# GpSimd's addition of the attention result waits for the end of the second normalisation: one decoder layer on eight cores

## The chip, the cores and the metric

The kernel runs on one Trainium2 chip, on eight cores at once. Each core handles one of the eight sequences of the batch by itself; the cores exchange nothing. The metric is the device time of the slowest core in microseconds (us). Five engines of a core matter here: TensorE (PE) multiplies matrices, VectorE (DVE) and ScalarE (ACT) work element by element, GpSimd (POOL) does small element-wise jobs on the side, and SyncE (SP) issues the transfers.

## The reference

For one sequence, with `x` of 512 tokens by 256 channels, three blocks follow one another. The change lies inside the first:

```
h = layer_norm(x, norm1_g, norm1_b)
q, k, v = split(h @ qkv_w.T);  q, k = elu(q) + 1, elu(k) + 1      # linear attention, 16 heads
attn = (q @ (k.T @ v)) / (q . sum(k) + 1e-6)
x1 = x + attn @ proj_w.T + proj_b                                # residual
h = layer_norm(x1, norm2_g, norm2_b)                             # second normalisation
h = gelu(h @ fc1_w.T + fc1_b) @ fc2_w.T + fc2_b                  # MLP, 1024 hidden
xa = layernorm(x + (x1 + h))                                     # end of block 1
xb = layernorm(xa + self_and_cross_attention(xa, ctx))           # block 2
out = layernorm(xb + ternary_ffn(xb))                            # block 3
```

## The kernel before

The 512 tokens are four tiles of 128 tokens (`NT = 4`), held as `[128 partitions, 4, 256]` in float32, and they are handled in two halves of two tiles (`TT = 2`). Every engine has its own instruction stream, written out by hand in program order; semaphores alone tie the streams together. There is no scheduler and no planner.

Around the change the streams are these.

VectorE: `add_residual("proj", ...)` (L1165) writes a half of `X1` from PSUM, `stats(2, ...)` (L1095 to L1099) takes its mean and variance, and this is done for both halves. Then `norm(2, X1, XN, ...)` (L1104) writes the four normalised tiles, one instruction for each, and each raises `norm_ready[2]` by one. Behind them stand four small copies (L1176), a tiny addition (L1177), the two sums over the absolute values of the 1024x256 weights `w1` and `w2` (L1182, two instructions of 2048 elements per partition), the splitting of the context keys into three bf16 parts (L142 to L148), and the quantising of the weights (L1187 to L1194).

GpSimd: `rstd(2, u)` (L429) raises variance to the power -0.5 for each half, which `norm(2, ...)` needs. Then come two additions (L456), one for each half: `XF` (which is `x + fc2_b`) becomes `XF + X1`. The next to read `XF` is VectorE's `add_residual("fc2", ...)` (also L1165), after the MLP, behind `xx_ready`; SyncE also waits once for `xx_ready`, in order to fill rows of a buffer of block 2.

TensorE: `turn_half("h2T", 2, u, ...)` (L671) transposes the normalised tiles as they come (a wait on `norm_ready[2]` for each tile), ScalarE's `normed_half` (L509) applies gain and bias and writes them to `HTR`, and `fc1(0)` (L767, 32 matmuls) starts when the first half is in `HTR`; but it stands behind the transposes of the second half in TensorE's stream. Between `fc1(0)` and `fc1(1)` stands one matmul (L780) that adds VectorE's two weight sums over the partitions and waits for both (`wsum_ready`). Then `fc1(1)` (L767) and `fc2` (L688) follow.

All buffers of this stage are parts of one large tile, so the profile calls them all `ARENA`.

Of the kernel before, what the change touches and what calls it, by code (L numbers as in the profile page):

```python
# [19 lines left out]
NT = S // P  # L20
# [118 lines left out]
def split_on(eng, src, rest, parts, done, M):  # L139

    count = M * SPLIT_STEPS
    eng.tensor_copy(parts[:, 0, :], src).then_inc(done, 1)  # L142
    eng.wait_ge(done, count + 1)
    eng.tensor_tensor(rest, src, parts[:, 0, :], ALU.subtract).then_inc(done, 1)
    eng.wait_ge(done, count + 2)
    eng.tensor_copy(parts[:, 1, :], rest).then_inc(done, 1)
    eng.wait_ge(done, count + 3)
    eng.tensor_tensor(parts[:, 2, :], rest, parts[:, 1, :], ALU.subtract).then_inc(done, 1)  # L148
# [8 lines left out]
def build(nc, x, ctxT, qkvT, projT, fc1T, fc2T, wB, wpT, w1T, w2T, vec, rows, const, fill, out):  # L157
    with ExitStack() as ctx:
# [114 lines left out]
        norm_ready = {n: sem(f"norm_ready{n}") for n in LN}  # L273
# [141 lines left out]
        @block.gpsimd  # L415
        def _(pool):
            pool.memset(IDLE[:, :], 0.0).then_inc(idle_set, 1)
            pool.wait_ge(idle_set, 1)
            pool.memset(HALFP[:, :], -0.5).then_inc(pool_setup, 1)
            pool.memset(RND[:, :], ROUND).then_inc(pool_setup, 1)  # L420
            pool.memset(ONES[:, :], 1.0).then_inc(pool_setup, 1)
            pool.memset(VT[:, :, :, P:P + 1], 1.0).then_inc(pool_setup, 1)
            pool.wait_ge(pool_setup, 4)

            def rstd(n, u, k):

                pool.wait_ge(var_ready[n], u + 1)
                cols = slice(u * k, (u + 1) * k)
                pool.tensor_tensor(RS[n][:, cols], VE[n][:, cols], HALFP[:, 0:k], ALU.pow).then_inc(rstd_ready[n], 1)  # L429

            def add_rows(dst, src, r):
                bias = ROWS[:, r:r + C].rearrange("p (a c) -> p a c", a=1).broadcast_to([P, NT, C])
                return pool.tensor_tensor(dst[:, :, :], src[:, :, :], bias, ALU.add)

            for u in range(2):
                rstd(1, u, TT)
            pool.wait_ge(rows_loaded, 16)
            for u in range(2):
                pool.wait_ge(x_loaded[u], 16)
            add_rows(XB, X, R_PROJ).then_inc(xb_ready, 1)  # L440
            add_rows(XF, X, R_FC2).then_inc(xf_ready, 1)


            for n, ap in enumerate((NRM[:, :, :], *(v[:, :, :, D:VA] for v in (*VS, *CVS)))):
                if n:
                    pool.wait_ge(mem_setup, n)
                pool.memset(ap, 1.0).then_inc(mem_setup, 1)
            pool.wait_ge(mem_setup, 5)
            for u in range(2):
                rstd(2, u, TT)  # L450
            pool.wait_ge(xf_ready, 1)
            for u in range(2):

                pool.wait_ge(freed["proj"], u + 1)
                tiles = slice(2 * u, 2 * u + 2)
                pool.tensor_tensor(XF[:, tiles, :], XF[:, tiles, :], X1[:, tiles, :], ALU.add).then_inc(xx_ready, 1)  # L456

            pool.wait_ge(xx_ready, 2)
            for u in range(2):
                rstd(3, u, TT)  # L460

            pool.wait_ge(norm_ready[3], NT)
            add_rows(Z, XA, R_WP).then_inc(z_ready, 1)

            pool.wait_ge(sqk_ready, 2)
            for r in range(NR // 2):
                pool.wait_ge(keys_stacked[0][r], 16 * BLK)
            pool.wait_ge(scores_ready, 2 * (TURN_JOBS[0][0][("flag",)] + 1))
            split_on(pool, CKF[:, :], CKF[:, :], CKSPL, split_ready["ck"], 1)
            for u in range(2):  # L470
                rstd(4, u, TT)

            for i, m in enumerate(PE_CONV):
                for k in range(3):
                    if i or k:
                        pool.wait_ge(taps_set, 3 * i + k)
                    else:
                        pool.wait_ge(rstd_ready[4], 2)
                    pool.tensor_scalar(TAPS[i][:, k, :], ident, vcol(V_CW + k * HT + m), None, ALU.mult).then_inc(taps_set, 1)

            for t in range(NT):
                pool.wait_ge(scl_ready, t + 1)
                pool.tensor_tensor(ISC[2][:, t:t + 1], ISC[2][:, t:t + 1], ISW[:, 1:2], ALU.mult).then_inc(isw_ready, 1)
            for t in range(NT):
                rstd(5, t, 1)
# [3 lines left out]
        def _(act):  # L489
# [102 lines left out]
            for M in range(NHALF):  # L592
                for c in range(NCH):
                    _, rows, _, _, w, heads, per = CHUNKS[c]
                    n = M * NCH + c
                    act.wait_ge(scores_ready, n + 1)
                    if n >= NPB:
                        act.wait_ge(probs_used, n + 1 - NPB)
                    act.activation(in_chunk(PB[n % NPB], rows, 0, w, len(heads), per),  # L599
                                   in_chunk(ps, rows, (n % 2) * 2 * BANK, w, len(heads), per), ACT.Exp).then_inc(exp_done, 1)  # L600
# [905 lines left out]
```

## Time and profile before

| | |
|---|---|
| time, median of 3 runs | 297.99 us (297.61 to 298.75) |
| the profiled execution: time | 298.87 us |
| its span, slowest core (core 2) | 296.6 us |
| spans of the eight cores | 291.3 to 296.6 us |
| TensorE busy | 260.6 us (88%) |
| VectorE busy | 166.3 us (56%) |
| ScalarE busy | 178.8 us (60%) |
| GpSimd busy | 35.9 us (12%) |

The time is 2.3 us more than the span of the slowest core: the start and the end of the program lie outside the span. "Busy" is the time in which an instruction of an engine runs, or stands at the head of the engine held up by something other than a semaphore. "Granted clock" is the share of full speed that TensorE's clock was given in a stretch. Times at the start of a row are microseconds from the start of that core's span, and each core has its own zero.

### The profile page before, as it was taken

Reading aid. Unit: us, or ns where it says so; the run is one execution under the profiler, and the core shown is the slowest. Engines: PE = TensorE matmul, PEld = TensorE weight load, DVE = VectorE, ACT = ScalarE, POOL = GpSimd, SP = SyncE. Lnnn points to the kernel's source line nnn. Section 1 sums busy time; section 2 is a strip of 40 time slices with the busy share of each in tenths; the row PEclk is TensorE's granted clock in tenths of the full one; section 3 lists DMA queues with packets and bytes.
Section 4 is the critical chain, followed back from the end, with each engine's and each line's share of the span. In section 5 each row is a group of like instructions: output and inputs, shape, how many; then the busy total and the mean of one; then the engine's idle time right before and its main releaser. Section 6 shows DMA issues by size and latency. Waiting matters only on the chain.

```text
span 296.6 us, 4107 instructions; the slowest of 8 cores (291.3 to 296.6 us)
## 1 busy us (share of the span) xinstructions
PE 260.6 (88%) x1536; PEld 130.5 (44%) x1536; DVE 166.3 (56%) x391; ACT 178.8 (60%) x219; POOL 35.9 (12%) x48
## 2 busy tenths in 40 slices
PE   0699979999998999999999899999999996199482
PEld 0485768888744232232224323333222444155372
DVE  3144499953358865778611222577751126769786
ACT  2232348430546678788897688788889780336571
POOL 2240050000300008400000000000000000720012
PEclk9998899988999999999999999999999997789879
DMA  7999400930014730070007060000000000000002
GB/s 170 300 326 292 125 1 3 241 96 0 1 42 108 192 88 3 0 165 5 0 6 166 21 177 23 0 0 3 0 0 6 0 3 0 0 0 0 0 2 72
DMA packets 13424, 19.56 MB, mean 66 GB/s; under 512 B 1740, under 2 KB 10444, under 8 KB 13388
## 3 DMA queue, kind: packets, MB, share of 16 engines
q1 hardware_dynamic: 13400, 19.25, 23.4%
q8 instruction: 14, 0.23, 0.4%
q14 instruction: 10, 0.08, 0.1%
HBM read 9.03 MB, written 0.52 MB: 32 GB/s over the span
## 4 chain that ended last, share of the span: by engine, by line
PE 72%; DVE 13%; issue 5%; ACT 4%; DMA 4%; SPq 2%; POOL 1%; POOLq 0%; DVEq 0%; ACTq 0%
PE ps L868 19%; PE ps L900 19%; PE ps L688 9%; PE ps L767 5%; DMA ARENA<-in_qkvT 3%; PE ps L934 3%; PE ps L710 2%; DVE ARENA L1410 2%; PE ps L804 2%; DVE ARENA L1104 2%; SPq L322 2%; ACT ARENA L599 1%; PE ps L680 1%; PE ps L1051 1%; DVE ST L1095 1%
## 5 line engine op out<-in xcount | busy, mean ns | idle before, releaser
L599 ACT ACTIVATE ARENA<-ps 128x1024 f32<-128x1024 f32 (+3 forms) x128 | 121.8, 995 | 28.5 <-PE ps L868 23.0
L868 PE MATMUL ps<-ARENA,CKS 99*128 99x512 bf16 (+1 forms) x208 | 61.3, 383 | 3.4 <-ACT ARENA L599 2.1
L900 PE MATMUL ps<-ARENA,CVS 128*17 128x512 f32 (+1 forms) x416 | 54.7, 598 | 0.0
L868 PEld LDWEIGHTS ps<-ARENA,CKS 99*128 99x128 bf16 (+1 forms) x208 | 14.9, 99 | 56.0 <-ACT ARENA L599 40.9
L429 POOL TENSOR_TENSOR RS<-VE,HALFP 128x2 f32<-128x2 f32 (+1 forms) x12 | 8.8, 734 | 195.5 <-DVE VE L1099 195.5
L688 PE MATMUL ps<-ARENA 128*128 128x256 f32 x112 | 29.4, 430 | 3.1 <-DMA ARENA<-in_qkvT 2.6
L1324 DVE TENSOR_REDUCE ARENA<-ps 128x1 f32<-128x512 f32 (+3 forms) x64 | 29.1, 486 | 1.4
L688 PEld LDWEIGHTS ps<-ARENA 128*128 128x128 f32 x112 | 24.4, 220 | 7.9 <-DMA ARENA<-in_qkvT 3.0
L1322 DVE TENSOR_TENSOR ps<-ps,CON 128x128 f32<-128x128 f32 x64 | 16.5, 292 | 12.8 <-PE ps L934 12.8
L1270 DVE COPY ARENA<-ps 128x512 f32<-128x512 f32 x8 | 5.5, 690 | 25.8 <-PE ps L900 25.8
L900 PEld LDWEIGHTS ps<-ARENA,CVS 128*17 128x17 f32 (+1 forms) x416 | 6.9, 95 | 21.2 <-issue 19.5
L767 PE MATMUL ps<-ARENA 128*128 128x256 f32 x64 | 14.8, 391 | 0.0
L868 PE MATMUL ps<-ARENA,KS 99*128 99x512 bf16 (+3 forms) x64 | 14.6, 302 | 0.1
L934 PE MATMUL ps<-KS,ARENA 96*128 96x512 bf16 (+3 forms) x64 | 13.3, 299 | 0.2 <-DVE ARENA L1324 0.2
L767 PEld LDWEIGHTS ps<-ARENA 128*128 128x128 f32 x64 | 12.3, 195 | 1.7
L871 PE MATMUL ps<-MTB,IDB 128*128 128x128 bf16 x64 | 12.2, 220 | 0.0
L671 PE MATMUL ps<-CON,ARENA 128*128 128x128 f32 x16 | 3.7, 366 | 9.1 <-DVE ARENA L1104 9.1
L868 PEld LDWEIGHTS ps<-ARENA,KS 99*128 99x128 bf16 x64 | 6.1, 98 | 12.3 <-ACT ARENA L599 6.2
L804 PE MATMUL ps<-XT,WX 128*128 128x512 f32 x24 | 11.3, 600 | 0.2 <-ACT XT L575 0.2
L900 PE MATMUL ps<-ARENA,VS 128*17 128x512 f32 (+3 forms) x128 | 10.8, 436 | 0.0
L1276 DVE RECIPROCAL ARENA<-ps 128x16 f32<-128x16 f32 x8 | 2.1, 257 | 15.0 <-PE ps L908 15.0
L1095 DVE BATCH_NORM_STATS2 ST<-ARENA 128x6 f32<-128x256 f32 x20 | 7.7, 420 | 4.7 <-DMA ARENA<-in_x 4.4
(159 smaller groups left out, 342.8 us busy)
## 6 DMA issues: line engine op xcount, KB each, us to landing
CKS<-CKSPL SPq DMA_DIRECT2D x24, 200.1 KB, 4.0
ARENA<-ARENA SPq DMA_DIRECT2D x24, 128.0 KB, 2.6
KS<-ARENA SPq DMA_DIRECT2D x12, 128.0 KB, 2.4
ARENA<-in_fc1T SPq DMA_DIRECT2D x1, 1024.0 KB, 10.5
ARENA<-in_fc2T SPq DMA_DIRECT2D x1, 1024.0 KB, 14.6
ARENA<-in_w1T SPq DMA_DIRECT2D x1, 1024.0 KB, 17.0
ARENA<-in_w2T SPq DMA_DIRECT2D x1, 1024.0 KB, 16.4
WX<-in_wB SPq DMA_DIRECT2D x2, 512.0 KB, 14.0
```

Of the source, the lines that this page charges most:

```text
L429: pool.tensor_tensor(RS[n][:, cols], VE[n][:, cols], HALFP[:, 0:k], ALU.pow).then_inc(rstd_ready[n], 1)
L599: act.activation(in_chunk(PB[n % NPB], rows, 0, w, len(heads), per), in_chunk(ps, rows, (n % 2) * 2 * BANK, w, len(heads), per), ACT.Exp). ...
L688: last = pe.matmul(dst[:, t * C:(t + 1) * C], src[:, c, tok:tok + P], w[:, c, w0:w0 + C], start=(c == 0), stop=(c == tiles - 1))
L767: last = pe.matmul(bank(B_FC1[j], m % 2 * TOK, (m % 2 + 1) * TOK), F1W[:, c, m * P:(m + 1) * P], HTR[:, c, u * TOK:(u + 1) * TOK], start=( ...
L804: last = pe.matmul(dst, WX[:, M, w + k, :], XT[:, k, :], start=(k == 0), stop=(k == KC - 1))
L868: last = pe.matmul(ps[0:rows, dst:dst + w], k[0:SROWS, h, t * P:t * P + rows], q[0:SROWS, h, q0:S], start=True, stop=c < NCROSS)
L871: last = pe.matmul(ps[:, dst:dst + P], IDB[:, :], MTB[:, :], start=False, stop=True)
L900: last = pe.matmul(acc[32 * j:32 * j + VA, q0:S], v[0:rows, t, h, :], PB[n % NPB][0:rows, src:src + w], start=t == 0, stop=t == tiles - 1)
L934: last = pe.matmul(dst[:, col:col + w], QS[0:KROWS, h, i * P:(i + 1) * P], KS[0:KROWS, h, 0:w], start=True, stop=True)
L1095: link(dve.bn_stats(ST[n][:, t, :], src[:, t, :]), t == tiles[-1])
L1322: link(dve.tensor_tensor(tile, tile, CON[:, K_MS:K_MS + P], ALU.add), m == len(SELF_MAX[n]) - 1)
L1324: last = dve.tensor_reduce(MX[:, h * NT + i:h * NT + i + 1], src[:, col:col + (i + 1) * P], AX.X, ALU.max)
```

## The change

GpSimd gets one more wait, ahead of its two additions: it does not start them before all four tiles of the second normalisation are written. Nothing is added, removed or put in another order on any engine, and no transfer changes.

```diff
             for u in range(2):
                 rstd(2, u, TT)
             pool.wait_ge(xf_ready, 1)
+            pool.wait_ge(norm_ready[2], NT)
             for u in range(2):
 
                 pool.wait_ge(freed["proj"], u + 1)
                 tiles = slice(2 * u, 2 * u + 2)
                 pool.tensor_tensor(XF[:, tiles, :], XF[:, tiles, :], X1[:, tiles, :], ALU.add).then_inc(xx_ready, 1)
```

## Rows read from the trace of the kernel before

**Rows 1.** The page: engines by busy time, and the chain that ended last.

```profile
PE 260.6 (88%) x1536; PEld 130.5 (44%) x1536; DVE 166.3 (56%) x391; ACT 178.8 (60%) x219; POOL 35.9 (12%) x48
PE 72%; DVE 13%; issue 5%; ACT 4%; DMA 4%; SPq 2%; POOL 1%; POOLq 0%; DVEq 0%; ACTq 0%
```

**Rows 2.** Cores: span, mean granted TensorE clock.

```profile
core 2: 296.6 us, clock 0.951
core 3: 296.1 us, clock 0.947
core 4: 295.3 us, clock 0.951
```

**Rows 3.** Chain that ended last, core 2, 36 to 60 us: start, length, what.

```profile
41.17 0.80 POOL RS L429
41.97 0.03 issue
42.00 2.63 DVE ARENA L1104 x2
44.63 0.04 issue
44.67 0.44 PE ps L671 x2
45.11 6.91 PE ps L767 x32
52.02 0.12 PE ps L780 x2
52.14 7.57 PE ps L767 x32
```

**Rows 4.** Timeline of all engines, core 2, 41.9 to 52.5 us: start, length.

```profile
41.93 2.54 POOL L456 TENSOR_TENSOR ARENA<-ARENA 128x512 f32<-128x512 f32 x2
42.27 1.02 ACT L509 ACTIVATE ARENA<-ps,VEC 128x256 f32<-128x256 f32 x2
43.40 0.44 PE L671 MATMUL ps<-CON,ARENA 128*128 128x128 f32 x2 [0.95 <-DVE ARENA L1104]
44.54 0.21 DVE L1176 CAST IDB<-CON 128x128 bf16<-128x128 f32 x1
44.67 0.44 PE L671 MATMUL ps<-CON,ARENA 128*128 128x128 f32 x2 [0.84 <-DVE ARENA L1104]
44.81 0.17 DVE L1176 CAST HSB<-CON 128x32 bf16<-128x32 f32 x1
44.95 7.07 PE L767 MATMUL ps<-ARENA 128*128 128x256 f32 x32
45.05 4.47 DVE L1182 TENSOR_REDUCE WS<-ARENA 128x1 f32<-128x2048 f32 x2
51.86 0.28 PE L780 MATMUL ps<-WS,ONES 128*128 128x2 f32 x2
```

**Rows 5.** Instructions of L1104 at 42 to 45 us, shortest/median/longest in ns.

```profile
L1104 DVE TENSOR_SCALAR ARENA<-ARENA,MV,RS x2: 1343/1348/1353, 42.0 to 43.3; 128x256 f32<-128x256 f32 x2
```

**Rows 6.** Timeline of VectorE, core 2: the first half's tiles, and after fc1.

```profile
41.00 0.73 DVE L1104 TENSOR_SCALAR ARENA<-ARENA,MV,RS 128x256 f32<-128x256 f32 x2
68.22 0.69 DVE L1165 TENSOR_TENSOR ARENA<-ps,ARENA 128x512 f32<-128x512 f32 x1 [5.08 <-PE ps L688]
```

**Rows 7.** Stretches, core 2: length, busy time by engine, PE clock, DMA.

```profile
44.00:56.00 12.00, 11.33 (x55) 10.04 (x56) 11.83 (x15) 7.98 (x15) 0.47 (x1) 1.00 0.34 83
57.00:71.00 14.00, 14.00 (x55) 11.87 (x54) 7.86 (x11) 3.17 (x6) 0.68 (x1) 0.81 0.34 95
72.00:94.00 22.00, 20.38 (x99) 13.21 (x99) 10.18 (x26) 10.10 (x16) 3.06 (x2) 1.00 0.14 38
```

**Rows 8.** Stretch and timeline of core 4 in the same stage.

```profile
44.00:48.00 4.00, 4.00 (x12) 3.29 (x13) 4.00 (x7) 3.38 (x4) 0.00 (x0) 0.57 0.00 0
44.36 8.65 PE L767 MATMUL ps<-ARENA 128*128 128x256 f32 x32
```

## The prediction

> **What bounds the kernel now.** I read the page first: TensorE is busy 88% of the span and holds 72% of the chain that ended last, while GpSimd is busy 12% and holds 1% [rows 1]. So GpSimd's own time buys nothing; it matters only through what it does to another engine. Next come the cores: core 2 has the longest span, with core 3 half a microsecond below it [rows 2]; both are on the same die, and I follow core 2.
>
> Then the chain at the place of the change. The reader should see one piece that is too long for what it is: two VectorE instructions of L1104, the last two tiles of the second normalisation, stand in the chain with 2.63 us [rows 3]. The same two-tile piece of the first half took 0.73 us a microsecond earlier [rows 6]. The instructions are alike, 128x256 float32 each. The timeline gives what differs: GpSimd's two additions run from 41.93 to 44.47, and the two slow tiles from 42.00 to 44.63 [rows 3, 4]. Taken singly the tiles took 1343 and 1353 ns [rows 5], and one addition takes 2.54/2 = 1.27 us. So each tile lasts as long as one addition and a little more: each is held up by one addition and then runs. That is a port that the two engines take in turn, read from lengths alone; no semaphore ties the two.
>
> TensorE feels this directly. It waited 0.95 us for the first of the tiles and 0.84 us for the second, and the 32 matmuls of fc1(0) then start at 44.95 [rows 4]. From there the chain is TensorE without a gap: 6.91, 0.12 and 7.57 us [rows 3], then 14.00 busy of 14 us and 20.38 of 22 [rows 7]. A start that is earlier here should therefore be passed on to what follows.
>
> **The change part by part.** It adds one wait on GpSimd, with no instruction of its own. Behind it stand the two additions, and behind those the work for the third normalisation. The first on VectorE to need them is L1165 at 68.22 [rows 6]. SyncE waits for them too, but behind a wait for the quantised weights, which VectorE makes only after the weight sums, whose end is 45.05 + 4.47 = 49.52 [rows 4]. The additions would end near 45.4 (below), some 23 us before that, so their lateness costs nothing; if this cover were gone, each microsecond would cost one.
>
> Step 1, the tiles. The third tile starts at 42.00 as now, since it waits for L429, which is unchanged. Unhindered, the two tiles take 0.73 us and end at 42.73 in place of 44.63: 1.90 us earlier.
>
> Step 2, what TensorE makes of it. Its two transposes of the fourth tile can start at 42.73 + 0.04 = 42.77 (0.04 is the step from the tile to the transposes now, 44.63 to 44.67, rows 3) and fc1(0) starts 44.95 - 44.67 = 0.28 later, at 43.05. But fc1(0) also needs the first half in HTR, and ScalarE writes that from 42.27 to 43.29 [rows 4]. It was hidden before and is late next. So fc1(0) starts at 43.29 + 0.04 = 43.33, and the gain is 44.95 - 43.33 = **1.62 us**, of the 1.90 that the tiles gain. The upper bound of this step is 1.90.
>
> Step 3, where the port wait goes. The additions now start at 42.73 + about 0.1 and last 2.54 us, so until 45.38. In this time VectorE has its four small copies and a tiny addition, which took 45.05 - 44.54 = 0.51 us together [rows 4]. The first goes through ahead of GpSimd; two of the following ones are held, as the tiles were. The rest of that list from HSB on takes 45.05 - 44.81 = 0.24 us, so the weight sums start at about 45.38 + 0.24 = 45.62, in place of 45.05. They last 4.47 us and end at 50.09. TensorE's L780 waits for them: it came at 51.86 and comes now at 51.86 - 1.62 = 50.24. The cover was 51.86 - 49.52 = 2.34 us and shrinks to 0.15. Cost taken: **0**. If all five small instructions came behind the additions, the sums would end at 45.38 + 0.51 + 4.47 = 50.36, which costs 0.12 us. This is the thinnest cover of the forecast.
>
> Do the weight sums themselves collide with GpSimd? No row of before shows this pair. From below the cost is nothing, as the additions end before the sums start; from above it is one addition, 1.27 us, less the 0.15. I take the lower end, since the order on VectorE puts the small instructions first. The Trainium skill, "SBUF — State Buffer", on the two separate sides of SBUF, says that VectorE shares one pair of ports with GpSimd and needs it only for instructions in a two-port mode or with two SBUF inputs; by that rule these sums (one input) would not collide at all, and no run here shows it yet.
>
> Step 4, behind the sums. All of VectorE's splitting and quantising moves 0.57 us later (45.62 - 45.05), while TensorE comes 1.62 us earlier to fc2. VectorE had 5.08 us of idle time before 68.22 [rows 6], and 5.08 - 0.57 - 1.62 = 2.89 us stay. Cost: 0.
>
> Step 5, the clock. From 57 to 71 us core 2 was granted 0.81, a level between 1.2 and 2.4 GHz, with full clock on both sides [rows 7], in the middle of unbroken matmuls. If this stretch moves with the work, it costs what it costs now. If it begins 1.62 us earlier and ends when it did, that is 0.19 x 1.62 = 0.31 us more. The Trainium skill, "TensorE: Matmul & The Clock Gate", on the peak-current limiter (Part 1), says that a die whose cores run dense matmuls together is taken to 13/16 of the clock and held there while the load lasts. Here the level of 0.81 agrees, but the trace does not agree on the end: the clock was back at 1.00 from 72 on, with TensorE still busy. By the rule the sum would lose at most those 0.31 us. I take 0, by the rows.
>
> Sum: 1.62 - 0 - 0 - 0 = 1.62 us. The profiled execution took 298.87 us, so 297.25; it lies 0.88 us above the median of 297.99, and the same step from the median gives 297.99 - 1.62 = 296.37, which I round to **296.4 us** (0.5% faster; a measurement of this kernel can tell about 0.5%, or 1.5 us, from no change).
>
> **The rivals.**
>
> A. The forecast: the tiles run free, ScalarE bounds the gain at 1.62 us, and it is passed on. Its own range is 295.9 to 296.9 (1.90 gained at most; 1.62 - 0.31 - 0.12 = 1.19 at least, and 0.1 us for rounding). Chance 0.65.
>
> B. More is gained, through the clock. On core 4 TensorE had the same two waits, and there the granted clock was 0.57 from 44 to 48, mostly its lower level, 1.2 GHz; fc1(0) took 8.65 us against 7.07 on core 2 [rows 4, 8]. So the short pauses can cost 1.58 us more, on one core or another. If the slowest core is hit by this in some runs of before, closing the pauses wins up to 1.62 + 1.58 = 3.20 us: 294.8. For it: it is in this trace. Against it: core 2, the slowest, was not hit, and core 4, which was, had a span of 295.3 us, still 1.3 below [rows 2]. The skill's page named above says in Part 1 that the idle clock is half of the busy one and that activity releases it, which by itself would make such pauses costly. Chance 0.15.
>
> C. The gain is given back before the end: a later wait, on a transfer or on another engine, ends when it did before, or the low clock stretch takes it. Result 297.4 to 298.2, near 297.9. For it: between 72 and 94 TensorE was idle for 22 - 20.38 = 1.62 us [rows 7] (by chance the size of the gain), and a fixed wait could hide there. Against it: those waits follow TensorE's own results. Chance 0.13.
>
> D. Slower: the low clock stretch grows. With the pauses gone, die 0 gets less rest ahead of it. The gain is used up when the stretch at 0.81 is 1.62/0.19 = 8.5 us longer than the 14 us shown, and the kernel is 0.5% slower when it is (1.62 + 1.5)/0.19 = 16.4 us longer: 299.5. For it: the stretch lies right behind. Against it: it ended by itself inside dense work. Chance 0.04.
>
> E. The change does nothing: the tiles would be slow for another reason than the additions, and stay at 1.35 us: 298.0. Only the agreement of two lengths speaks against it, but it fits both tiles. Chance 0.03.
>
> **How the numbers follow.** A lies across the edge of 0.5% (296.5): I give two thirds of it to faster, 0.43, and B wholly, 0.15, so 0.58. Slower by over 0.5% has D, 0.04. The rest is the same, 0.38. The range reaches from most of B to half of C: 294.9 to 297.7, and leaves out D, E and the ends.
>
> **What would show it.** On every core the tiles of L1104 at 42 us take 0.73 us a pair, and TensorE waits under 0.5 us at L671 and L767. The additions of L456 (one line lower now) start right after the tiles. The small copies take over 1 us singly at two places, and the weight sums start about 0.6 us later. L780 starts without a wait, or with one under 0.2 us. fc1(0) starts 1.6 us earlier, and so does the first matmul of block 2. Wrong would be: weight sums that are themselves over 3 us long, a wait at L780 of a microsecond, or a start of block 2 at its old time.

## The result, and the profile after

Over 27 runs of each kernel on the same chip the changed kernel took 297.48 us in the median and the kernel before 298.16 us. The ratio is 0.9953, with a 95% interval from 0.9935 to 0.9971; it compares fast runs alone, and so leaves out, among others, two runs of the changed kernel at 319 and 321 us in which one die was granted a lower clock, while the medians, 0.68 us apart, are of all runs. By the ratio the change is worth 1.40 us (0.86 to 1.94); the forecast said 1.62. The gain is clear of noise and lies just below the 0.5% under which I had said that no change could be told: with 27 runs it can, by this interval.

The page of the changed kernel (engines by busy time, and the chain that ended last) hardly differs from [rows 1]. From this view nobody would find the gain.

```profile
PE 261.0 (89%) x1536; PEld 130.5 (44%) x1536; DVE 167.3 (57%) x391; ACT 178.8 (61%) x219; POOL 36.0 (12%) x48
PE 72%; DVE 12%; ACT 5%; issue 5%; DMA 3%; SPq 2%; POOLq 0%; POOL 0%; DVEq 0%; ACTq 0%
```

The place itself does show it. This is the timeline of all engines of core 2 with the change (start, length, engine, line, instruction). Lines behind the new wait are one higher than before: L1105 is the normalisation, L1177 the small copies, L1178 the tiny addition, L1183 the weight sums, L672 the transposes, L768 fc1.

```profile
36.18 0.69 DVE L1166 TENSOR_TENSOR ARENA<-ps,ARENA 128x512 f32<-128x512 f32 x1 [3.29 <-PE ps L689]
...
40.92 0.73 DVE L1105 TENSOR_SCALAR ARENA<-ARENA,MV,RS 128x256 f32<-128x256 f32 x2 [0.27 <-POOL RS L429]
...
41.18 1.02 ACT L510 ACTIVATE ARENA<-ps,VEC 128x256 f32<-128x256 f32 x2
...
41.39 0.76 PE L672 MATMUL ps<-CON,ARENA 128*128 128x128 f32 x4
41.57 0.22 DVE L1177 CAST IDB<-CON 128x128 bf16<-128x128 f32 x1
41.70 0.22 DVE L1177 CAST MTB<-CON 128x128 bf16<-128x128 f32 x1
...
41.79 2.56 POOL L457 TENSOR_TENSOR ARENA<-ARENA 128x512 f32<-128x512 f32 x2 [0.91 <-issue]
41.84 1.29 DVE L1177 CAST HSB<-CON 128x32 bf16<-128x32 f32 x1
...
42.30 7.14 PE L768 MATMUL ps<-ARENA 128*128 128x256 f32 x32 [0.15 <-issue]
43.04 0.17 DVE L1177 CAST HCB<-CON 128x32 bf16<-128x32 f32 x1
43.13 1.24 DVE L1178 TENSOR_TENSOR BV<-VEC 128x2 f32<-128x2 f32 x1
...
44.29 4.47 DVE L1183 TENSOR_REDUCE WS<-ARENA 128x1 f32<-128x2048 f32 x2
...
49.28 0.28 PE L781 MATMUL ps<-WS,ONES 128*128 128x2 f32 x2
```

Read from top to bottom: the two tiles are back at 0.73 us, against 2.62 before; the transposes run as one piece of four; the additions start 0.14 us after the tiles; the hold now falls on two trifles, a copy of 32 columns with 1.29 us (0.17 in [rows 4]) and an addition of two columns with 1.24 us. That core started its work 1.09 us earlier for reasons outside the change (VectorE's first residual addition stands at 36.18, and at 37.27 before), so stages are compared by their distance from that addition:

```profile
37.27 0.69 DVE L1165 TENSOR_TENSOR ARENA<-ps,ARENA 128x512 f32<-128x512 f32 x1 [3.47 <-PE ps L688]
```

To fc1(0) it was 44.95 - 37.27 = 7.68 us and is 42.30 - 36.18 = 6.12: 1.56 us less. On the eight cores the distance was 7.68 to 7.89 and is 6.12 to 6.13. To the first scores of block 2 it was 93.85 - 37.27 = 56.58 and is 91.20 - 36.18 = 55.02, again 1.56 less on this core (1.4 to 1.8 on the other three of its die). Before, and with the change:

```profile
93.85 1.02 PE L868 MATMUL ps<-ARENA,CKS 99*128 99x512 bf16 x4 [1.23 <-issue]
```
```profile
91.20 1.02 PE L869 MATMUL ps<-ARENA,CKS 99*128 99x512 bf16 x4 [1.16 <-issue]
```

The chain that ended last, in order of time (start, length, what), has lost VectorE and GpSimd at this place altogether. It had gone over L429 and L1104 [rows 3] and now stays on TensorE:

```profile
41.14 0.22 PE ps L753 x2
41.36 0.03 issue
41.39 0.76 PE ps L672 x4
42.15 0.15 issue
42.30 7.14 PE ps L768 x32
```

A stretch at 0.81 follows as in [rows 7], with full clock behind it (columns as there):

```profile
55.00:69.00 14.00, 14.00 (x55) 11.88 (x54) 9.80 (x14) 3.05 (x6) 0.70 (x1) 0.81 0.44 114
70.00:92.00 22.00, 20.46 (x100) 13.06 (x99) 10.72 (x27) 10.26 (x17) 3.06 (x2) 1.00 0.16 43
```

### The profile page after: what moved, and what is told of

It is laid out like the page before. It is cut to its first block, busy times and chain, and to the rows that moved or that the text cites. A ratio compares the mean times of both kernels' runs of the same rounds, so it can differ in the third digit from the quotient of the medians.

```text
span 294.2 us, 4107 instructions; the slowest of 8 cores (291.1 to 294.2 us)
## 1 busy us (share of the span) xinstructions
PE 261.0 (89%) x1536; PEld 130.5 (44%) x1536; DVE 167.3 (57%) x391; ACT 178.8 (61%) x219; POOL 36.0 (12%) x48
## 4 chain that ended last, share of the span: by engine, by line
PE 72%; DVE 12%; ACT 5%; issue 5%; DMA 3%; SPq 2%; POOLq 0%; POOL 0%; DVEq 0%; ACTq 0%
PE ps L869 19%; PE ps L901 19%; PE ps L689 10%; PE ps L768 5%; PE ps L935 3%; ACT ARENA L600 2%; PE ps L711 2%; DVE ARENA L1411 2%; PE ps L753 2%; DMA CON<-in_const 2%; PE ps L805 2%; SPq L322 2%; PE ps L681 1%; PE ps L920 1%; DVE ARENA L1427 1%
## 5 line engine op out<-in xcount | busy, mean ns | idle before, releaser
L429 POOL TENSOR_TENSOR RS<-VE,HALFP 128x2 f32<-128x2 f32 (+1 forms) x12 | 8.8, 735 | 192.7 <-DVE VE L1100 192.7
L768 PE MATMUL ps<-ARENA 128*128 128x256 f32 x64 | 14.6, 388 | 0.2 <-issue 0.2
L768 PEld LDWEIGHTS ps<-ARENA 128*128 128x128 f32 x64 | 12.2, 193 | 2.0 <-issue 0.4
L672 PE MATMUL ps<-CON,ARENA 128*128 128x128 f32 x16 | 3.5, 364 | 7.8 <-DMA CON<-in_const 7.8
```

The costliest lines, as they stand in the source:

```text
L768: last = pe.matmul(bank(B_FC1[j], m % 2 * TOK, (m % 2 + 1) * TOK), F1W[:, c, m * P:(m + 1) * P], HTR[:, c, u * TOK:(u + 1) * TOK], start=( ...
```

## The experiments

The chips of the experiments granted their cores other clocks. In most executions on three of the four, some cores kept full clock up to about 240 us and others stood at 0.81 for about 160 us, so that the slowest core says little about the change. Two readings are used instead: distances within the traces, and the mean span of the cores that kept full clock (all with a span under 300 us), over all executions of a kernel and of the kernel before on the same chip. The standard error of such a mean is 0.1 to 0.3 us. As a measure of what no change looks like: the kernel before, run again beside the others, came out at -0.35 us (c_before, 12 cores) and +0.10 us (c_before2, 94 cores). So differences between rows of a few tenths of a us say nothing.

| kernel | to fc1(0), full clock | mean span at full clock (cores) | before, same chip (cores) | difference |
|---|---|---|---|---|
| before (c_before, c_before2) | 7.68 (one core 7.88) | | | |
| changed (c_after) | 6.12 | 288.99 (18) | 291.33 (46) | -2.34 |
| e1_none | 6.12 | 289.37 (30) | 291.47 (56) | -2.10 |
| e2_three | 6.12 | 289.12 (26) | 291.47 (56) | -2.35 |
| e3_four | 6.12 | 289.51 (32) | 291.47 (56) | -1.96 |
| e4_sum | 6.12 | 289.17 (46) | 291.47 (56) | -2.30 |
| e5_short | 6.60 | 289.96 (18) | 291.29 (30) | -1.33 |
| e6_flag | not seen | 288.50 (12) | 291.29 (30) | -2.79 |
| e7_fill | not seen | 291.38 (12) | 291.29 (30) | +0.09 |
| e8_both | 6.12 | 288.45 (38) | 291.33 (46) | -2.88 |
| e9_fill2 | 7.69 | 290.43 (94) | 291.44 (184) | -1.01 |

**No additions at all.** In the changed kernel GpSimd's `tensor_tensor` is replaced by a fill of one column; the residual lacks the attention result. (Left out below: the column's tile, and a wait that keeps the two fills in order.)

```diff
-                pool.tensor_tensor(XF[:, tiles, :], XF[:, tiles, :], X1[:, tiles, :], ALU.add).then_inc(xx_ready, 1)
+                pool.memset(SPARE[:, :], 0.0).then_inc(xx_ready, 1)
```

> The changed kernel with GpSimd's two additions left out of the computation (a one-column fill stands in their place, so the attention result is missing from the first block's residual); everything else and the wait are kept. Theory P (the two engines take a port in turn, and the moved additions are hidden): the small copies are no longer held, the weight sums start 0.5 to 1.0 us earlier than in the changed kernel, fc1(0) starts 6.1 us after VectorE's first residual addition as in the changed kernel (7.7 before), and the time is that of the changed kernel, 0.3 to 0.8% under before. Rival Q (the moved additions still cost something further down): 0.3% or more faster than the changed kernel, so 0.8 to 1.2% under before.

VectorE on a core at full clock:

```profile
39.82 0.74 DVE L1107 TENSOR_SCALAR ARENA<-ARENA,MV,RS 128x256 f32<-128x256 f32 x2 [0.27 <-POOL RS L430]
...
40.74 0.18 DVE L1179 CAST HSB<-CON 128x32 bf16<-128x32 f32 x1
...
40.98 4.47 DVE L1185 TENSOR_REDUCE WS<-ARENA 128x1 f32<-128x2048 f32 x2
```

The sums start 40.98 - 39.82 = 1.16 us after the start of the tiles, against 44.29 - 40.92 = 3.37 with the change: the moved hold costs VectorE 2.2 us, more than the 0.5 to 1.0 I had expected. fc1(0) starts at 6.12 in both. The span of the full-clock cores is not below that of the changed kernel (289.37 and 288.99, each against its own before: -2.10 and -2.34). So the moved additions cost nothing that these means can tell (to about 0.3 us), and the change has about all that removing them could give here. Rival Q, which asked for 0.9 us, falls.

**Wait for three tiles.**

```diff
-            pool.wait_ge(norm_ready[2], NT)
+            pool.wait_ge(norm_ready[2], NT - 1)
```

> The changed kernel with the wait for three of the four normalised tiles in place of four. Theory P, port taken by whoever comes first: the third tile is free (0.41 us); the fourth is ready to start in the same moment as GpSimd, and since VectorE starts it 0.04 us or so after the third while GpSimd needs 0.1 to 0.3 us to wake, the fourth is free too; fc1(0) 6.1 us after the first residual addition and the time is that of the changed kernel. Rival R (GpSimd wins the port when both want it): the fourth tile takes 1.3 us, fc1(0) is 7.0 us after, and half of the gain is gone (0.2% under before).

```profile
39.44 0.73 DVE L1105 TENSOR_SCALAR ARENA<-ARENA,MV,RS 128x256 f32<-128x256 f32 x2 [0.27 <-POOL RS L429]
40.09 1.29 DVE L1177 CAST IDB<-CON 128x128 bf16<-128x128 f32 x1
41.31 1.31 DVE L1177 CAST MTB<-CON 128x128 bf16<-128x128 f32 x1
```
```profile
39.99 2.54 POOL L457 TENSOR_TENSOR ARENA<-ARENA 128x512 f32<-128x512 f32 x2 [0.58 <-issue]
```

GpSimd's additions start at 39.99 here, while the fourth tile runs (the pair ends at 39.44 + 0.73 = 40.17). The tile is not lengthened; the next two copies are held. What has started goes on, and what comes next waits. Rival R falls, and the exact place of the wait turns out not to matter by one tile.

**Twice as much on GpSimd.** Two more additions, written to a tile that is free, ahead of the two.

```diff
             pool.wait_ge(norm_ready[2], NT)
+            for u in range(2):
+                pool.tensor_tensor(XB[:, 2 * u:2 * u + 2, :], XF[:, 2 * u:2 * u + 2, :], X1[:, 2 * u:2 * u + 2, :], ALU.add)
```

> The changed kernel with two more additions of the same size on GpSimd, ahead of its two (they write a sum into a tile that is free then), so that GpSimd is busy for 5.1 us in place of 2.54. Theory P, in the form that the weight sums do not need the shared port: the copy HSB and the tiny addition BV are held by the first two additions as in the changed kernel, the sums start when they do there (4.5 us both together) and run beside the other two, L780 has no wait, and the time is that of the changed kernel. Rival S (every VectorE instruction is held while GpSimd runs): the two sums end 1.3 to 2.5 us later, TensorE waits 0.8 to 2 us at L780, and the time is 0.3 to 0.7% above the changed kernel, about that of before.

VectorE and then GpSimd, same core:

```profile
39.91 1.28 DVE L1179 CAST HSB<-CON 128x32 bf16<-128x32 f32 x1
...
41.19 1.24 DVE L1180 TENSOR_TENSOR BV<-VEC 128x2 f32<-128x2 f32 x1
42.35 4.47 DVE L1185 TENSOR_REDUCE WS<-ARENA 128x1 f32<-128x2048 f32 x2
```
```profile
39.86 2.55 POOL L454 TENSOR_TENSOR ARENA<-ARENA 128x512 f32<-128x512 f32 x2 [0.92 <-DVE ARENA L1107]
42.37 2.51 POOL L459 TENSOR_TENSOR ARENA<-ARENA 128x512 f32<-128x512 f32 x2
```

The sums run from 42.35 beside GpSimd's third and fourth addition and still take 4.47 us, and TensorE reaches the matmul between the two fc1 halves at the same distance (13.10 us) as with the change. This pair was the unknown of the forecast's step 3; its price at that matmul is 0. (The mean span gained 0.4 us less than that of the changed kernel on another chip, with a standard error of about 0.2; the distance to the matmul shows none of it.) Rival S falls. The rule quoted there from the Trainium skill, "SBUF — State Buffer", on the two separate sides, agrees with this run.

**Wait for the first weight sum.**

```diff
-            pool.wait_ge(norm_ready[2], NT)
+            pool.wait_ge(wsum_ready, 1)
```

> The changed kernel with the wait of GpSimd put on the first of the two weight sums in place of the fourth normalised tile. Theory P: no small copy is held (0.2 us each), the sums start 0.9 us earlier than with the change, the first addition runs beside the second sum, and the second addition holds VectorE's copy of the context keys (L142, 0.98 us alone) by 0.3 us or less; fc1(0) is 6.1 us after the first residual addition, and the time is that of the changed kernel within 0.2%. Rival S (sums are held too): the second sum takes 3.5 us in place of 2.27.

```profile
40.40 4.47 DVE L1183 TENSOR_REDUCE WS<-ARENA 128x1 f32<-128x2048 f32 x2
44.79 1.38 DVE L142 CAST CKSPL<-CKF 128x1601 bf16<-128x1601 f32 x1
```

No small copy is held; the sums start 5.90 us after the first residual addition, 2.2 us earlier than with the change, where I had said 0.9; the copy of the keys takes 1.38 in place of 0.98 us, 0.40 us of hold where I had said 0.3. The ratio to before is 0.999 (0.9972 to 1.0009), from cores mostly at 0.81; at full clock it gains 2.30 us like the change. That VectorE gets through 1.8 us earlier brings nothing that can be seen.

**Shorter additions in the kernel before.** The same work in four instructions.

```diff
-                pool.tensor_tensor(XF[:, tiles, :], XF[:, tiles, :], X1[:, tiles, :], ALU.add).then_inc(xx_ready, 1)
+                for t in (2 * u, 2 * u + 1):
+                    add = pool.tensor_tensor(XF[:, t, :], XF[:, t, :], X1[:, t, :], ALU.add)
+                add.then_inc(xx_ready, 1)
```

> The kernel before, with each of GpSimd's two additions cut in two by tiles: four of 128x256 in place of two of 128x512, started as before right after the second variance. Theory P, in which a VectorE instruction is held for what is left of one GpSimd instruction: the third and fourth tile take 0.7 to 0.75 us each in place of 1.35, the pair ends 1.2 us earlier, fc1(0) starts 6.5 us after the first residual addition (7.7 before, 6.1 with the change), and the next small copies are held too; the time is 0.3 to 0.5% under before. Rival T (GpSimd's work as a whole holds VectorE until it is done, or its memory traffic slows it): the pair still ends after 2.6 us, and the time is that of before.

```profile
39.33 2.87 POOL L457 TENSOR_TENSOR ARENA<-ARENA 128x256 f32<-128x256 f32 x4
```
```profile
39.40 1.53 DVE L1106 TENSOR_SCALAR ARENA<-ARENA,MV,RS 128x256 f32<-128x256 f32 x2 [0.27 <-POOL RS L429]
40.85 0.75 DVE L1178 CAST IDB<-CON 128x128 bf16<-128x128 f32 x1
41.52 0.76 DVE L1178 CAST MTB<-CON 128x128 bf16<-128x128 f32 x1
```

This is the plainest evidence for the mechanism. Four VectorE instructions in a row take about 0.76 us each, and four GpSimd instructions of 2.87/4 = 0.72 us run beside them: one holds one. GpSimd's total is longer than before (2.87 against 2.54), and yet the pair of tiles is 1.09 us shorter. fc1(0) starts at 6.60 and full-clock cores gain 1.33 us. Rival T falls.

**The flag.** The changed kernel, with the splitting of the second half's keys also held back. In block 2 VectorE's product of one element stood 1.85 us beside it (before, a row of the chain that ended last: start, length):

```profile
115.19 1.86 DVE PRD L1224
```

```diff
+            pool.wait_ge(flag_ready, 2)
             split_on(pool, CKF[:, :], CKF[:, :], CKSPL, split_ready["ck"], 1)
```

> The changed kernel with the same kind of wait at a second place: GpSimd's splitting of the context keys of the second half in block 2 starts only when VectorE has settled its flag. There VectorE's one-element product (L1224) took 1.85 us before, held by GpSimd's L144. Theory P: it takes 0.15 us, and the jobs behind it come 1.7 us earlier. TensorE was busy 7.80 of 8 us there, so the time is that of the changed kernel within 0.1%. Rival U (the product is on the path that sets the end, as the chain shows it): 0.4 to 0.6% faster than the changed kernel.

With it, shortest/median/longest of the two halves in ns:

```profile
L1226 DVE TENSOR_TENSOR PRD<-PRD x2: 148/148/148, 96.3 to 123.7; 1x1 f32<-1x1 f32 x2
```

The product is down to 0.148 us, so the hold is gone at a second place too. Whether that saves time is another question. The ratio to before is 0.9966 (0.9945 to 0.9988), which does not separate it from the changed kernel's 0.9953 on another chip. The next run puts both changes together.

**Both other places.** The wait for the first weight sum and the wait for the flag.

> The changed kernel with both other places of the wait: the additions behind the first weight sum, the splitting of the keys behind the flag. Theory P: no VectorE instruction in the two places is held by more than 0.4 us; since neither hold was on TensorE's path, the time is that of the changed kernel within 0.15%. Rival U (the hold at the flag costs time): 0.2 to 0.5% under the changed kernel, most on cores at full clock.

The ratio to before is 0.9973 (0.9941 to 1.0004). At full clock its mean is 288.45 us and that of the changed kernel on the same chip 288.99, 0.54 us less with a standard error near 0.2. In the traces I find no stage that is shorter by this much: the distance to the third matmul of the first half's output projection (L919, near 183 us) is 141.28 and 141.96 us on its two full-clock cores, 141.63 to 141.89 with the change. A gain over the changed kernel is suggested, but not shown.

**The kernel before, and the changed one, on the chip of e8_both.**

> The kernel before, unchanged, as one of the compared kernels. It gives its trace on this chip, where many cores were granted 0.81 for 160 us. Every theory: its time is that of before. At 0.81 TensorE reaches the transposes of the third tile later, so its wait is shorter: fc1(0) starts 7.9 us after the first residual addition, 1.0 us later than the 6.88 of the runs with the change, and not 1.6. At full clock 7.68. If rival B holds, some of the full-clock cores show half clock in fc1(0), with 16.2 us in place of 14.6 to L780.

> The changed kernel, again. On cores at full clock its span is 1.6 us under before by the pause alone (theory P), 2.0 to 2.4 us under if rival B adds its part (the half clock that the pause causes on some cores); on cores at 0.81 for 160 us it is 1.0 us under by the pause alone.

Two cores of c_before, at 0.81 and at full clock from 22 to 180 us (stretch; then TensorE busy, weight loads, VectorE, ScalarE, GpSimd, clock, transfers):

```profile
22.00:180.00 158.00, 154.63 (x734) 79.43 (x733) 86.08 (x193) 85.29 (x109) 17.03 (x11) 0.81 0.27 71
```
```profile
22.00:180.00 158.00, 151.83 (x913) 77.53 (x912) 91.81 (x206) 103.17 (x130) 17.05 (x11) 1.00 0.31 84
```

On the cores at 0.81 TensorE comes later to the transposes and waits less:

```profile
43.44 0.49 PE L671 MATMUL ps<-CON,ARENA 128*128 128x128 f32 x2 [0.32 <-DVE ARENA L1104]
44.71 0.49 PE L671 MATMUL ps<-CON,ARENA 128*128 128x128 f32 x2 [0.79 <-DVE ARENA L1104]
```

The distance to fc1(0) is 7.88 to 7.89 there before and 6.88 with the change, 1.0 us as expected; 0.56 us of it is left near 183 us (164.62 against 164.06 on the mean of four cores, single cores up to 0.3 from their mean). The mean spans of such cores differ by 0.7 us (313.90 and 313.18), where I had said 1.0. At full clock the distance near 183 us falls by 1.49 us, from 143.23 to 141.74 (means of three and four cores). One full-clock core of c_before stands apart with 144.79: it had half clock in fc1(0).

**The pauses filled.** TensorE gets something to do while it waits in the kernel before; the tiles stay held. Run twice, the second time on a chip where nearly all cores kept full clock.

```diff
+            for t in (TT, TT + 1):
+                for n in range(4):
+                    pe.transpose(bank(B_H2T[1], 0, P) if t == TT else bank(B_H2T[1], P, 2 * P), ident, ident)
+                pe.wait_ge(norm_ready[2], t + 1)
...
```

> The kernel before, with eight idle transposes for TensorE to do while it waits for the third and fourth tile (four ahead of each wait, into a bank that the real transposes overwrite); the tiles stay held. It tests rival B of the prediction, that the pauses themselves cost more than their length through TensorE's clock. Theory P: fc1(0) starts 7.7 to 7.8 us after the first residual addition, and the time is that of before (within 0.2%), since the gain of the change is the length of the pause alone. Rival B: no core has a stretch at half clock in fc1(0), and the time is 0.2 to 0.5% under before.

> The kernel before with eight idle transposes in TensorE's pauses, a second time, for a trace of cores at full clock. Such cores gained 2.3 us by the change, of which the pause is 1.56. If the rest is the half clock that the pauses cause (rival B), no full-clock core shows half clock near 44 us, fc1(0) starts 7.7 us after the first residual addition, and the mean span of full-clock cores is 0.5 to 0.8 us under that of before. If the rest comes from elsewhere, it is within 0.2 us of before.

> The kernel before, unchanged, a second time: one more trace for the share of cores with half clock in fc1(0). By rival B it is a quarter to a half of the cores at full clock, none of those at 0.81.

Before, in c_before2, the stretch from 42 to 46 us of core 0, then that of core 1 (columns as above):

```profile
42.00:46.00 4.00, 3.91 (x13) 3.21 (x14) 4.00 (x8) 3.41 (x4) 0.00 (x0) 0.64 0.00 0
```
```profile
42.00:46.00 4.00, 3.99 (x20) 3.55 (x21) 4.00 (x7) 3.49 (x4) 0.00 (x0) 1.00 0.00 0
```

And fc1(0) in the timelines of the same two cores:

```profile
42.37 8.76 PE L767 MATMUL ps<-ARENA 128*128 128x256 f32 x32
```
```profile
42.29 7.07 PE L767 MATMUL ps<-ARENA 128*128 128x256 f32 x32
```

The two cores waited the same 0.95 and 0.84 us (within 0.01), and on one of them the clock then fell to its lower level, 1.2 GHz, for 3.4 us. That core reaches the first scores of block 2 at 55.5 us after the first residual addition and the other at 53.9: 1.6 us is what the low clock costs. Six of the eight cores show it in this trace. With the pauses filled (e9_fill2) none does, with the same start of fc1(0):

```profile
41.67 7.07 PE L767 MATMUL ps<-ARENA 128*128 128x256 f32 x32
```

Nor does any of the 30 full-clock cores in the traces of kernels with a wait ahead of the additions (the two traces of the changed kernel, e1_none to e4_sum, e8_both), where the pauses are gone. The first run with filled pauses (e7_fill) had few full-clock cores, none of them in its trace, and shows nothing (0.9978, 0.9953 to 1.0002). The second is clear: 294.17 us in the median against 294.65 before, ratio 0.9978 (0.9967 to 0.9989), and 1.01 us less in mean span, although the tiles are as slow as ever. c_before2, an unchanged kernel beside it, gave 1.0005 (0.9992 to 1.0019). So rival B's effect is real on cores at full clock, and larger than the 0.8 us at the upper end of my expectation; with six of eight cores at 1.6 us each, 1.2 us would fit.

## Why the prediction was right, and where it was not

**What bounds it, and the cause.** The reading of two row lengths, that each tile is held by one addition, is shown by three runs: shorter additions hold shorter (e5_short), no additions hold nothing (e1_none), and a tile that has started is not held (e2_three).

**Step 1, the tiles:** 1.90 us forecast, 2.62 - 0.73 = 1.89 found.

**Step 2, what TensorE makes of it:** 1.62 forecast, 1.56 found, on every core within 0.01 with the same clock before and after. ScalarE's writing of the first half does end the wait (it ends at 42.20, fc1 starts at 42.30), 0.10 us after it instead of the 0.04 I had set. TensorE alone would have been ready sooner. It begins with the fourth tile at 41.71 (PEld is its weight load), and in [rows 4] fc1 started 0.28 us after that point, which gives 41.99. So ScalarE costs 0.31 us, against 43.33 - 43.05 = 0.28 in the forecast:

```profile
41.71 0.20 PEld L672 LDWEIGHTS ps<-CON,ARENA 128*128 128x128 f32 x2
```

**Step 3, where the hold goes.** Two small instructions are held, as forecast, but they are a copy and the addition of two columns, not two neighbours: the copy between them slips through. So the sums start 44.29 - 36.18 = 8.11 us after the first residual addition, where it was 45.05 - 37.27 = 7.78: 0.33 us later and not 0.57. This is the step that the prediction had wrong in its detail: the sums did not have to wait behind a row of small jobs after the additions, but started as the last addition ended. The cover at the matmul between the halves is 49.28 - (44.29 + 4.47) = 0.52 us and not 0.15. The cost is nothing, as taken.

**Step 4:** VectorE's idle time before fc2's addition was forecast at 2.89 us and is 3.03:

```profile
65.41 0.69 DVE L1166 TENSOR_TENSOR ARENA<-ps,ARENA 128x512 f32<-128x512 f32 x1 [3.03 <-PE ps L689]
```

**Step 5, the clock at 0.81:** on cores 0 to 3 two stretches of 15.1 us each, in both kernels. The second did not quite move with the work: on core 2 it began at 56.5 and begins at 54.9 us, 19.2 and 18.7 us after the first residual addition, while the work came 1.56 us earlier. But it is as long as before, with TensorE busy throughout, and so costs the same: nothing more, as taken.

**The sum.** 1.62 forecast; 1.56 in the trace; 1.40 (0.86 to 1.94) in the times. The small rest is within the interval, and the end of the kernel can move by more: the half-clock time of core 2 behind 240 us was 17.5 us in the trace of before and 22.7 with the change. The absolute time fits less well than the difference. The measured median of 297.48 us lies 1.1 us above the 296.4 forecast and outside rival A's own 295.9 to 296.9; it would by itself have looked like rival C. The ratio, applied to the 297.99 us that the forecast started from, gives 296.6, and the distances in the traces say which of the two it is. I had also given 0.58 to a gain over 0.5% and 0.38 to a smaller one or none; it was 0.47%.

**The rivals.** Here the prediction was wrong in form. I set B, the clock, beside A as another case with a chance of 0.15. It is not another case but a second term, which depends on the core: of the 20 cores that had full clock ahead of fc1(0) in the three traces of the kernel before, 9 fell to half clock in it, worth 1.6 us each, so about 0.7 us in the mean, which with 1.49 us gives 2.2; measured were 2.34 us (c_after). This sum is rough, since the share differs from chip to chip: 2 of 8, 1 of 4 and 6 of 8 in the three traces, and c_after ran on the chip with 1 of 4. On cores that stood at 0.81 none had it. On the chip of the 27 runs cores 0 to 3, the slowest ones among them, had no half clock there in the profile of before, and the gain was about that of A. C, D and E fall with the traces: nothing is given back before block 2 on core 2, the low stretch did not grow, and the tiles are fast.

## What to carry to other kernels

An instruction that takes much longer than others of its kind, and ends together with one of another engine, may be held by it; look for such a pair before looking for a semaphore. Here only VectorE was held: a GpSimd addition took 1.27 us beside the tiles and 1.26 beside the sums. The remedy is not to make the side engine faster but to let it start when the other engine has only work that nobody waits for, and a wait on the last instruction that matters is enough. Cutting its instructions shorter helps too, but less (1.09 us off the pair of tiles in e5_short, against 1.89). Measure the gain where the next engine starts, not at the instruction that got shorter: 1.89 us became 1.56.

## What the runs showed of the hardware

- GpSimd's additions held VectorE's scaling, copies and two-operand additions for one whole GpSimd instruction, down to one of 128x2 (1.24 us in place of 0.14), but not its reductions (4.47 us for the two, with GpSimd's additions beside them in e3_four and without in e1_none).
- Two pauses of TensorE of 0.95 and 0.84 us, 0.44 us of transposes apart, were followed on 9 of 20 full-clock cores by 3.4 us at 1.2 GHz, which cost 1.6 us. With the pauses filled (e9_fill2) or gone it happened on none of 38.
- The level of 0.81 is not tied to the kernel alone: the same program had it for 15 us twice, for 161 us, or never, and in e1_none on cores 6 and 7 only, while 4 and 5 of the same die kept full clock. The Trainium skill, "TensorE: Matmul & The Clock Gate", Part 1, says that the peak-current limiter takes the whole die to this level; these rows (cores, span, mean clock) differ, and they decide here.

```profile
core 4: 288.8 us, clock 0.965
core 5: 289.6 us, clock 0.961
core 6: 314.1 us, clock 0.867
core 7: 313.7 us, clock 0.867
```

- At 0.81 for 160 us the kernel takes about 8% longer (317.31 against 294.65 us for the kernel before on two chips), and a saving in VectorE's work is worth less: 1.0 us in place of 1.56 at fc1(0).
